# A binary convolution block on one core: both bank sets in the opening, one plan for the passed channels, take-off behind 14 products

**Trace summary.** The page is one execution under the profiler, slowest core; times in us unless marked ns, Lnnn a source line. Parts: engine busy times, 40 slices in busy tenths (PEclk is TensorE's granted clock), DMA queues, the critical chain, the costliest instruction groups (busy, mean ns, idle before and its releaser), DMA issues. The chain is left out here.

```text
span 506.5 us, 6963 instructions
## 1 busy us (share of the span) xinstructions
PE 461.4 (91%) x2628; PEld 255.2 (50%) x2628; DVE 453.3 (89%) x361; ACT 417.7 (82%) x227; POOL 136.4 (27%) x131
## 2 busy tenths in 40 slices
PE   5999989999999899999999999999999999999670
PEld 2455545555555455555555555555555555555330
DVE  4677998999999999999999999999999999999574
ACT  2676896979999888978998788978998789878963
POOL 0011222223332232233332232333332232334210
PEclk9899999999999999999999999999999999999986
DMA  7999997899999999999999999999999999999997
GB/s 305 427 364 428 426 422 325 325 428 415 423 407 429 425 422 423 395 428 416 431 413 423 426 423 420 404 427 422 432 415 424 426 422 425 412 382 393 429 426 325
DMA packets 24426, 206.83 MB, mean 408 GB/s; under 512 B 3296, under 2 KB 3296, under 8 KB 12512
## 3 DMA queue, kind: packets, MB, share of 16 engines
q1 hardware_dynamic: 12352, 103.95, 50.7%
q0 software_dynamic: 7168, 51.38, 24.2%
q10 hardware_dynamic: 4896, 51.38, 23.9%
HBM read 103.95 MB, written 102.76 MB: 408 GB/s over the span
## 5 line engine op out<-in xcount | busy, mean ns | idle before, releaser
L458 PE MATMUL conv<-packed,signs 128*128 128x392 f16 x2304 | 414.3, 335 | 27.3 <-DVE main L334 17.1
L458 PEld LDWEIGHTS conv<-packed,signs 128*128 128x128 f16 x2304 | 223.3, 98 | 207.7 <-issue 44.1
L627 POOL TENSOR_SCALAR main<-main,t 128x1568 f32<-128x1568 f32 x58 | 95.3, 1643 | 225.4 <-DVE packed L319 218.9
L530 ACT ACTIVATE low_conv<-conv 128x1568 f16<-128x1568 f32 x64 | 94.0, 1468 | 62.0 <-PE conv L458 62.0
L334 DVE SCALAR_TENSOR_TENSOR main<-conv,t,main 128x1568 f32<-128x1568 f32 x64 | 118.3, 1848 | 17.2 <-PE conv L468 17.2
L326 DVE SCALAR_TENSOR_TENSOR main<-low_conv,t,main 128x1568 f32<-128x1568 f16 x64 | 120.8, 1889 | 3.3 <-ACT low_conv L530 3.3
L568 ACT ACTIVATE high<-main,t 128x3136 f32<-128x3136 f32 x32 | 92.7, 2897 | 5.3 <-DVE main L341 5.3
L587 ACT ACTIVATE main<-main,t 128x3136 f32<-128x3136 f32 x30 | 87.0, 2900 | 2.2 <-DVE main L341 1.5
L319 DVE TENSOR_TENSOR packed<-upper,lower 128x1680 f16<-128x1680 f16 x64 | 66.2, 1034 | 11.3 <-PE conv L458 4.2
L341 DVE TENSOR_SCALAR main<-main,t 128x3136 f32<-128x3136 f32 (+1 forms) x37 | 67.5, 1824 | 1.4
L540 ACT ACTIVATE upper<-main,t 128x1624 f16<-128x1624 f32 x31 | 50.9, 1641 | 5.4 <-DMA main<-x 5.4
(11 more groups left out here) (43 smaller groups left out, 20.5 us busy)
## 6 DMA issues: line engine op xcount, KB each, us to landing
main<-x SPq DMA_DIRECT2D x31, 1568.0 KB, 15.1
out<-main ACTq DMA_DIRECT2D x30, 1568.0 KB, 11.6
pass<-x SPq DMA_DIRECT2D x32, 784.0 KB, 12.1
main<-x SPq DMA_DIRECT2D x32, 784.0 KB, 8.4
out<-high POOLq DMA_DIRECT2D x32, 784.0 KB, 8.6
out<-pass POOLq DMA_DIRECT2D x32, 784.0 KB, 12.5
out<-main ACTq DMA_DIRECT2D x4, 784.0 KB, 6.7
main<-w SPq DMA_DIRECT2D x2, 576.0 KB, 8.5
```

The source lines that it names most:

```text
L458: ins = nc.tensor.matmul(conv[b][:, chunk * BANK:chunk * BANK + CHUNK], signs[k][:, tap * P:(tap + 1) * P], window[:, :, 0:SIDE], start=(t ...
L530: nc.scalar.activation(chunk_view(low_conv[b][:, :]), bank_view(b), ACT.Copy, bias=0.0, scale=GRID / RADIX).then_inc(low_ready[k], 1)
L627: return nc.gpsimd.tensor_scalar(part, part, high[:, 1:2], low[:, 1:2], ALU.min, ALU.max)
```

**Old kernel.**

- time, median of 3 executions: 507.87 us (507.7 to 508.65)
- profiled execution, its own time: 508.29 us
- its span: 506.5 us
- PE busy: 461.4 us (91%), 2628 matmuls
- DVE busy: 453.3 us (89%)
- ACT busy: 417.7 us (82%)
- DMA: 206.83 MB, mean 408 GB/s over the span
- a rounding on ACT (L530), a sum on DVE (L334, L326): 1468 ns, 1848 ns, 1889 ns
- a clip (L341), a packing (L319), a half's signs (L294) on DVE: 1824 ns, 1034 ns, 1060 ns
- a half's signs on ACT (L540), `high` (L568), a pass add (L577): 1641 ns, 2897 ns, 1592 ns

**Task.**

```python
def bconv3x3(x, w): ...            # conv of sign(x) with sign(w), 3x3, padding 1
def bn(x, gamma, beta, mean, var): ...  # x * inv + (beta - mean * inv)

x_act, x_idle = (x[:, :P], x[:, P:])            # x: (32, 256, 56, 56) fp32, P = 128
out = bn(bconv3x3(x_act, w1), bn1_gamma, bn1_beta, bn1_mean, bn1_var)
out = hardtanh(out + x_act)
x_idle = x_idle + move0_bias[None, :, None, None]
out = channel_shuffle(jnp.concatenate([out, x_idle], axis=1))
x_act2, x_idle2 = (out[:, :P], out[:, P:])
out = bn(bconv3x3(x_act2, w2), bn2_gamma, bn2_beta, bn2_mean, bn2_var)
out = hardtanh(out + x_act2)
x_idle2 = x_idle2 + move1_bias[None, :, None, None]
return channel_shuffle(jnp.concatenate([out, x_idle2], axis=1))
```

**Change tried.** The first seven convolutions, in the order (0,0), (0,1), (0,2), (0,3), (1,0), (1,1), (0,4) as (k, image), take the two bank sets and the two packed buffers in turn, whichever k they belong to. Steps 0 to 3 are written out by hand on each engine: TensorE runs convolution 0 of the first four images one behind the other, each take-off behind 8 products of the next, with no filler between, and then convolution 1 of images 0 and 1. The warm-up before the first convolution has 32 products where it had 24. The passed channels follow one table over all steps, and the loops of SyncE and ScalarE are now written out. In all steps the take-off of k = 0 stands behind 14 products of k = 1 where it stood behind 16.

```diff
...
@@ -38,10 +39,10 @@
 AHEAD = 3
 AHEAD_AT_START = 5
 PASS_AT_START = 4
-PASS_TURN = 6
-WARM_UP = 24
-WARM_GAP = 8
+WARM_UP = 32
 FILL = 12
+FIRST = 14
...
-def steps(fori, unroll, head, turns, count=IMAGES + 3):
-    for c in range(head):
...
+OPENING = ((0, 0), (0, 1), (0, 2), (0, 3), (1, 0), (1, 1), (0, 4))
 def buffers(k, n):
+    if isinstance(n, int) and (k, n) in OPENING:
+        at = OPENING.index((k, n))
+        return at % 2, *((OPENING[at - 2][0], OPENING[at - 2][1] + 1) if at >= 2 else (0, 0))
     if k == 1 and isinstance(n, int) and n == IMAGES - 2:
-        return 0, IMAGES
+        return 0, 0, IMAGES
     if k == 1 and is_last(n):
-        return 1, IMAGES - 2
-    return k, n
+        return 1, 1, IMAGES - 2
+    return k, k, n
...
-PASS_HEAD_LOADS = {c: (c + PASS_AT_START - 1,) for c in (1, 2, 3, 4)}
-PASS_LOADS = {5: (8,), 6: (9,), 7: (10,), 9: (11,), 10: (12,), 11: (13,)}
-PASS_LAST_LOADS = {5: (8, 9), 6: (10, 11), 7: (12, 13)}
-PASS_HEAD_ADDS = {1: (0, 1), 2: (2, 3), 3: (4, 5)}
-PASS_ADDS = {4: (6,), 5: (7,), 7: (8,), 8: (9,), 9: (10,), 11: (11,)}
-PASS_LAST_ADDS = {4: (6,), 5: (7,), 7: (8, 9), 8: (10, 11), 9: (12, 13)}
-def passes(it, c, head, turn, last):
-    table = turn if not isinstance(it, int) else last if it else head
-    return [(it * PASS_TURN + k, k % PASS_SLOTS, it + k // PASS_SLOTS) for k in table.get(c, ())]
+PASS_LOADS = {1: (4, 5), 2: (6,), 3: (7, 8), 4: (9,), 5: (10,), 7: (11,), 8: (12,), 10: (13,), 11: (14,),
+    13: (15,), 15: (16,), 16: (17,), 18: (18,), 19: (19,), 21: (20,), 23: (21,), 24: (22,), 26: (23,),
+    27: (24,), 28: (25,), 29: (26, 27), 30: (28, 29), 31: (30, 31)}
+PASS_ADDS = {0: (0,), 1: (1,), 2: (2, 3), 3: (4, 5, 6), 4: (7,), 5: (8,), 6: (9,), 7: (10,), 9: (11,),
+    10: (12,), 12: (13,), 13: (14,), 15: (15,), 17: (16,), 18: (17,), 20: (18,), 21: (19,), 23: (20,),
+    25: (21,), 26: (22,), 28: (23,), 29: (24,), 30: (25,), 31: (26, 27), 32: (28, 29), 33: (30, 31)}
...
-            def load_pass(n, slot, turn, reused=True):
-                if reused:
+            def load_pass(n):
+                slot, turn = n % PASS_SLOTS, n // PASS_SLOTS
+                if turn:
                     sp.wait_ge(pass_out[slot], turn * 16)
-                src = x[bass.ds(n, 1), P + HALF:2 * P, :].rearrange("o i (h q) -> (o i h) q", h=2)
+                src = x[n:n + 1, P + HALF:2 * P, :].rearrange("o i (h q) -> (o i h) q", h=2)
                 sp.dma_start(pass_tile[slot][:, :], src).then_inc(pass_in[slot], 16)
...
                 load_act(0, c, reused=False)
-                load_pass(c - 2, c - 2, 0, reused=False)
-            load_pass(PASS_AT_START - 1, PASS_AT_START - 1, 0, reused=False)
-            for it, c in steps(sp.Fori, MAIN_SLOTS, head=MAIN_SLOTS - AHEAD, turns=3, count=IMAGES + 1):
-                peeled = isinstance(it, int) and it == 0
+                load_pass(c - 2)
+            load_pass(PASS_AT_START - 1)
+            it = 0
+            for c in range(IMAGES + 1):
                 leaving = image(it, c - 1)
                 if leaving is not None:
                     load_mix(it, c - 1)
-                for n, slot, turn in passes(it, c, PASS_HEAD_LOADS, PASS_LOADS, PASS_LAST_LOADS):
-                    load_pass(n, slot, turn, reused=not peeled or n >= PASS_SLOTS)
-                ahead = c + AHEAD_AT_START - 1 if peeled and c < MAIN_SLOTS - AHEAD else c + AHEAD
-                if image(it, ahead) is not None and not (peeled and c == 0) and not (peeled and c < MAIN_SLOTS - AHEAD and ahead >= MAIN_SLOTS):
-                    if peeled and ahead == MAIN_SLOTS - 1:
+                for n in PASS_LOADS.get(c, ()):
+                    load_pass(n)
+                ahead = c + AHEAD_AT_START - 1 if c < MAIN_SLOTS - AHEAD else c + AHEAD
+                if image(it, ahead) is not None and c > 0 and not (c < MAIN_SLOTS - AHEAD and ahead >= MAIN_SLOTS):
+                    if ahead == MAIN_SLOTS - 1:
                         sp.wait_ge(s_signs[0], 1)
                         sp.wait_ge(s_signs[1], 1)
-                    load_act(it, ahead, reused=not peeled or ahead >= MAIN_SLOTS)
+                    load_act(it, ahead, reused=ahead >= MAIN_SLOTS)
...
             def pack(k, n, reused=True):
-                b, users = buffers(k, n)
+                b, by, users = buffers(k, n)
                 dve.wait_ge(upper_ready[k], n + 1)
                 dve.wait_ge(lower_ready[k], n + 1)
                 if reused:
-                    dve.wait_ge(conv_ready[b], users)
+                    dve.wait_ge(conv_ready[by], users)
...
@@ -397,21 +399,56 @@
             nc.vector.tensor_tensor(high_add, bias[:, 0:1], par[:, MOVE1:MOVE1 + 1], ALU.add).then_inc(s_params, 1)
             dve.wait_ge(s_params, 1)
+            scale_lower(1)
+            pack(0, 1, reused=False)
             take_signs(1)
-            for it, c in steps(dve.Fori, MAIN_SLOTS, head=4, turns=3):
+            def take_second(it, c, reused=True):
+                n = image(it, c)
+                slot, turn = main_slot(it, c)
+                dve.wait_ge(mix_in[slot], turn * 16 + 16)
+                dve.wait_ge(clipped[0], n + 1)
+                take_upper(1, main[slot], thresh, n, reused)
+                take_lower(1, main[slot], thresh, n, reused)
+                pack(1, n)
+            def clip_first(it, c):
+                n = image(it, c)
+                clip(0, main[main_slot(it, c)[0]][:, :], (low_summed, n), (up_summed, n))
+            sum_low(0, main[0], 0)
+            sum_up(0, main[0], 0)
+            scale_lower(2)
+            pack(0, 2)
+            clip_first(0, 0)
+            sum_low(0, main[1], 1)
+            sum_up(0, main[1], 1)
+            clip_first(0, 1)
+            scale_lower(3)
+            pack(0, 3)
+            sum_low(0, main[2], 2)
+            sum_up(0, main[2], 2)
+            take_second(0, 0, reused=False)
+            clip_first(0, 2)
+            sum_low(0, main[3], 3)
+            sum_up(0, main[3], 3)
+            take_second(0, 1)
+            scale_lower(4)
+            pack(0, 4)
+            sum_low(1, main[0], 0)
+            sum_up(1, main[0], 0)
+            for it, c in steps(dve.Fori, MAIN_SLOTS, head=4, turns=3, skip=4):
                 now, leaving, before, last, ahead = (image(it, c + d) for d in (0, -1, -2, -3, 1))
                 if leaving is not None:
-                    clip(0, main[main_slot(it, c - 1)[0]][:, :], (low_summed, leaving), (up_summed, leaving))
+                    clip_first(it, c - 1)
                 if before is not None:
-                    slot, turn = main_slot(it, c - 2)
-                    dve.wait_ge(mix_in[slot], turn * 16 + 16)
-                    dve.wait_ge(clipped[0], before + 1)
-                    take_upper(1, main[slot], thresh, before, reused=last is not None)
-                    take_lower(1, main[slot], thresh, before, reused=last is not None)
-                    pack(1, before, reused=last is not None)
+                    take_second(it, c - 2)
...
@@ -447,17 +484,16 @@
         @block.tensor
         def _(pe):
-            def taps(k, n, first, count):
+            def products(k, n, first, stop):
                 b = buffers(k, n)[0]
-                for tap in range(first, first + count):
+                for tap, chunk in list(product(range(TAPS), range(CHUNKS)))[first:stop]:
...
@@ -481,39 +517,51 @@
             pe.wait_ge(s_chain, 1)
             keep_busy(WARM_UP)
             pe.wait_ge(s_signs[0], 1)
-            for it, c in steps(pe.Fori, 1, head=3, turns=IMAGES - 3):
+            for n in range(4):
+                pe.wait_ge(packed_ready[0], n + 1)
+                if n >= 2:
+                    pe.wait_ge(up_summed[0], n - 1)
+                products(0, n, 0, 8)
+                if n >= 1:
+                    take_off(0, n - 1)
+                products(0, n, 8, TAPS * CHUNKS).then_inc(conv_ready[0], 1)
+            pe.wait_ge(s_signs[1], 1)
+            for n in range(2):
+                pe.wait_ge(packed_ready[1], n + 1)
+                pe.wait_ge(up_summed[0], n + 3)
+                products(1, n, 0, FIRST)
+                if n == 0:
+                    take_off(0, 3)
+                else:
+                    take_off(1, 0)
+                products(1, n, FIRST, TAPS * CHUNKS).then_inc(conv_ready[1], 1)
+            for it, c in steps(pe.Fori, 1, head=5, turns=IMAGES - 5, skip=4):
                 now, before, last = (image(it, c - d, 1) for d in (0, 2, 3))
                 if now is not None:
+                    by, users = buffers(0, now)[1:]
                     pe.wait_ge(packed_ready[0], now + 1)
-                    if not isinstance(now, int) or now > 0:
-                        pe.wait_ge(up_summed[0], now)
-                    taps(0, now, 0, 5)
+                    pe.wait_ge(up_summed[by], users)
+                    products(0, now, 0, 20)
                 if last is not None and (now is not None or before is None):
```

(127 more changed lines are left out.)

**After the run.** Run time stayed within half a per cent, up by 0.39%.

| | kernel before | changed kernel |
|---|---|---|
| time, median of 22 executions each | 508.04 us (506.99 to 509.47) | 509.98 us (507.37 to 513.65) |
| ratio to the kernel before | | 1.0039, 95% interval 1.0022 to 1.0056 |
| span of the profiled execution | 506.5 us | 508.0 us (its own time 509.82 us) |
| PE / DVE / ACT busy | 461.4 / 453.3 / 417.7 us | 457.7 / 457.6 / 417.8 us |

The changed kernel is 0.4% slower.

A forecast was written before the change was run, and what follows sets the result against it. Bounds: a serial chain in the opening, then TensorE and VectorE waiting for each other each step. Opening 3 to 4 us and take-off 9 us made 12 us, for 496; DMA gave back 3 us: 499 us, range 494 to 504.5.

The forecast's parts named there:

- The earlier take-off: Steady steps: take-off two products earlier removes most of VectorE's 0.52 us wait; 0.33 us on 27 steps, 9 us.
- The DMA takes back some 3 us: Late in the kernel, mix loads and last stores give back some 3 us, at about 424 GB/s behind the opening.
- The rival that I gave 510 us for: Mix loads late from a saturated DMA in most steps, VectorE's opening order stalls, all gains eaten: 510 us; slower 0.04.
- Convolution 0 of image 4 begins at 60 to 61 us: Opening: the convolution of image 4 starts near 60 to 61 us, not about 64.0, so 3 to 4 us earlier.
- The count of VectorE's order: Opening: packing of image 3 about 2.5 us late; convolution 1's two packings, behind mix loads, lose some 3 us more.
- The longer warm-up: Start: it shortens the 2.62 us gap, so the first convolution runs at full clock, about 1 us of the opening's gain.
- The even plan of passes: Passed channels: it only helps to fill the DMA's hole at 75 to 90 us, which has 298 GB/s.

The follow-up runs named there:

- old steps late: Changed kernel with the new load and add steps for passed channels up to image 10, the old ones from image 11 on: 507.58 us, 0.9982.
- old steps early: Changed kernel with the old load and add steps for passed channels of images 4 to 10, the new ones from image 11 on: 510.99 us, 1.0032.

**Why the prediction was wrong.**

The forecast was 499 us, in a range of 494 to 504.5; the kernel took 509.98 us against 508.04, slower by 0.4%. **The main cause is that with all its transfers the kernel does not get faster in its steady part when its engines do: the DMA engines were already busy all the time there (share 1.01), and what the engines gained came back as waits of VectorE for the mix loads, the channels that convolution 1 needs beside the clipped image, and as longer instructions.** It shows in a run of the changed kernel in which GpSimd clips ahead of its pass store. VectorE's low sums took 6.0 us less in the stretch from 100 to 460 us, its waits for mix loads grew by 5.6 us, the products in it went from 2015 to 2016, and the time stayed at 508.6 us. With 25.7 MB less to store, the same kernel did 2069 products in that stretch and took 489.1 us, in its one execution. **A second cause turned the rest into a loss: the new plan of the passed channels costs about 0.9%.** With the plan of the kernel before put back, the changed kernel took 505.8 us, 0.9945 of the kernel before.

- *The earlier take-off removes VectorE's wait, 0.33 us on each of 27 steps, all on the path.* The wait did go, from 8.4 to 0.5 us in 100 to 460 us, and steps of 13.80 us appeared where 14.14 had been the shortest. That it lies wholly on the path was wrong, and this is the step that failed: in the changed kernel the stretch kept its length (2014 and 2015 products; 21 steps took 302.0 and 302.1 us). Of 7.9 us gained, 4.9 went into low sums that a clip on GpSimd made longer and 3.4 into waits for mix loads. With the take-off moved alone, the kernel took 505.6 us, 0.9943 of the kernel before, a third of the 9 us, and in the traces only 0.9 us of it lies in those 21 steps.
- *The DMA takes back some 3 us, late in the kernel, at about 424 GB/s behind the opening.* That the DMA would take something back was right, its size and its place were wrong. Over the whole span VectorE waited for mix loads 17.6 us in 12 times, after 5.4 us in 6 before, from the opening on, and the steady stretch moved 409 GB/s and not 424. Bytes alone don't explain it either: the changed kernel moved 3.8 MB less than the kernel before in 100 to 460 us, and got no further; its loads took the DMA engines longer, and why stays open. The rival that I gave 510 us for, late mix loads in most steps and a stalled opening, is the nearest to what happened, and it got only the chance of 0.04 for slower. That its time fits to the microsecond is luck: mix loads came late in 12 of 32 cases, and it did not name the plan or the clips.
- *A clip on GpSimd was no part of the sum.* The wait for the take-off had kept VectorE's low sum behind most of the clip. With the wait gone, the sum ran into it in steps with a pass store: 2.65 us for 1.84 us. With less to store, and the clip issued ahead of the pass store, nearly all steps took 13.8 us. The Trainium skill, "SBUF — State Buffer", section "Who interferes with whom", says that a VectorE instruction with two inputs in SBUF contends with a GpSimd instruction that reads SBUF. The trace agrees: the low sum, with both inputs in SBUF, stretches, and the sum that reads the banks beside the same kind of clip stays at 1.85 us.
- *Convolution 0 of image 4 begins at 60 to 61 us, 3 to 4 us earlier.* It began at 66.9 us, 3.1 us later than before. The count of VectorE's order was nearly right: with the old plan of the passed channels it began at 61.3 us. What failed is the price of the mix load, some 16 us for the second one and not the 9.0 us of the median, as two pass loads and a main load stood ahead of it; with one pass load fewer it was 11.5 us. TensorE then idled for 6.09 us. Even where the opening was earlier no time came of it: the changed kernel with the old plan took 505.8 us, the kernel before with the take-off alone moved 505.6.
- *The longer warm-up gives 1 us on the first convolution.* It did not. The 32 filler products took 7.38 us where 24 took 6.80, so they ended 0.6 us later only. TensorE idled 2.12 us ahead of the convolution, and the first 20 us have a granted clock of 0.91 in both kernels. The trace of the kernel before with the take-off alone moved has 1.00 there with 24 filler products and a gap of 2.76 us, so this clock also differs between executions.
- *The even plan of passes only helps to fill the hole.* It filled it, 426 GB/s for 298 in 75 to 90 us, and it cost: the changed kernel took 1.0039 of the kernel before and with the old plan 0.9945. Filling the hole brought forward bytes on which nothing waited, ahead of bytes on which VectorE did. Most likely the early steps of the plan cost it, for in the traces the kernel with the old plan was 5 us ahead of a repeat of the changed kernel when VectorE came to the sums of step 7, and 5 us ahead at the end. Runs with half of the old plan each did not settle it: with the old steps late it took 0.9982 of the kernel before, and with the old steps early 1.0032, as the seam of the two plans made a wait of 6.74 us for a mix load behind two pass loads.

**What to carry to other kernels.**

Where the DMA share is 1.00 in a stretch, count an engine's gain as nothing until a run with fewer bytes shows that the stretch gets shorter; the time of a fixed number of steps tells this better than any list of waits. Ahead of a load that an engine waits for, put no load that can come later: a plan that only evens out the bytes may still lengthen the one latency that matters. When a run is to single out a part of a plan, look first whether joining the parts makes a fault that neither had. And before you take away a short wait, look for what it keeps apart: here a wait of 0.37 us kept most of a collision of two engines' instructions away, and on GpSimd an instruction behind an in-order wait for another engine is the one that comes late.

**What the runs showed of the hardware.**

The same loads took the DMA engines longer in the changed kernel. The queue of SyncE before, after, and in the kernel before with 25.7 MB less to store (packets, MB, share of 16 engines):

```profile
q1 hardware_dynamic: 12352, 103.95, 50.7%
```

```profile
q1 hardware_dynamic: 12352, 103.95, 51.8%
```

```profile
q1 hardware_dynamic: 12352, 103.95, 56.8%
```

That is 256.8 us (0.507 x 506.5), 263.1 us (0.518 x 508.0) and 283.4 us (0.568 x 498.9) of all 16 engines for the same packets and bytes. In the other traces with all transfers these loads took 259 to 263 us where the plan of passed channels is new, all or in part, and 255 to 256 us where it is the old one. What 100 to 460 us moved, before and after:

```profile
DMA packets 16783, 150.96 MB, mean 419 GB/s; under 512 B 2223, under 2 KB 2223, under 8 KB 7273
```

```profile
DMA packets 16175, 147.17 MB, mean 409 GB/s; under 512 B 2155, under 2 KB 2155, under 8 KB 6729
```

The share was full in both, so a share of 1.00 is no fixed rate. In this trace most packets of a main load take 469 ns, but from 235 to 238 us, with hardly a store under way, the 53 packets of SyncE's queue averaged 789 ns, at 234 GB/s for all queues. Loads thus took longer where fewer stores ran beside them, there and in the kernel with less to store; by what means is not shown. With 25.7 MB less to store the changed kernel's DMA share was still 0.96 in 100 to 460 us, at 369 GB/s, and yet VectorE waited for mix loads for 0.2 us only.
